# Queues of VectorE and TensorE reordered at both ends of a differential attention, with thirty unread products in TensorE's waits

**Profile.** How to read it: one execution, slowest core, us unless ns; L and a number is a source line. 1 busy time by engine, 2 the same in 40 slices (tenths; PEclk the granted TensorE clock), 3 DMA queues, 4 the chain that set the end, 5 groups by cost and what they waited for, 6 DMA issues and landing times. The chain is left out here.

```text
span 851.2 us, 16296 instructions
## 1 busy us (share of the span) xinstructions
PE 671.1 (79%) x4710; PEld 502.5 (59%) x4710; DVE 504.2 (59%) x1434; ACT 312.1 (37%) x742; POOL 336.9 (40%) x348
## 2 busy tenths in 40 slices
PE   4889999657888888857675888888548878889758
PEld 1346576646777777645443555555437767767536
DVE  3666675575555555416848688888655545546315
ACT  2544543231333333340131677775212333333310
POOL 2000101004777777751121232210115777777740
PEclk9999999766999999989795899999657999999969
DMA  9993000033888884349896000000113888884348
GB/s 303 299 348 104 0 0 1 1 124 92 250 258 262 264 264 155 118 176 384 213 310 220 2 2 1 2 3 1 38 45 115 271 244 260 253 239 148 113 173 331
DMA packets 130181, 135.84 MB, mean 160 GB/s; under 512 B 10793, under 2 KB 117242, under 8 KB 128083
## 3 DMA queue, kind: packets, MB, share of 16 engines
q1 hardware_dynamic: 115794, 94.04, 35.0%
q0 software_dynamic: 14336, 41.17, 15.7%
HBM read 98.21 MB, written 37.75 MB: 160 GB/s over the span
## 5 line engine op out<-in xcount | busy, mean ns | idle before, releaser
L1060 POOL DMA_INDIRECT moe_xg<-xn_rows,moe_row x128 | 140.3, 1096 | 119.8 <-issue 104.8
L1067 POOL DMA_INDIRECT y_rows<-moe_y,moe_y_row x128 | 135.0, 1055 | 40.1 <-issue 33.0
L1139 PE MATMUL moe_bank<-all_ring,moe_xgT 128*128 (+1 forms) x512 | 148.5, 414 | 0.0
L1235 ACT ACTIVATE moe_y<-moe_bank,moe_weight 128x256 f32<-128x256 f32 x128 | 60.7, 474 | 147.4 <-DMA y_rows<-moe_y,moe_y_row 142.8
L1350 DVE TENSOR_TENSOR moe_h<-moe_act_g,moe_bank 128x128 f32<-128x128 f32 x128 | 36.8, 287 | 111.1 <-ACT moe_act_g L1222 109.6
L1139 PEld LDWEIGHTS moe_bank<-all_ring,moe_xgT 128*128 128x128 f32 x512 | 95.2, 207 | 7.7
L2008 DVE TENSOR_REDUCE diff_neg_max<-diff_p_a 128x2 f32<-128x512 f32 x128 | 82.4, 687 | 22.9 <-PE diff_p_a L1640 22.2
L1120 PEld LDWEIGHTS moe_bank<-all_cb,moe_hot 128*128 128x128 bf16 x1024 | 78.9, 161 | 20.7 <-DVE moe_hot L1318 19.9
L1120 PE MATMUL moe_bank<-all_cb,moe_hot 128*128 128x2 bf16 x1024 | 78.5, 198 | 15.8 <-DVE moe_hot L1318 14.9
L1318 DVE TENSOR_TENSOR moe_hot<-all_cb,both_pos 128x1024 bf16<-128x1024 bf16 x128 | 87.8, 690 | 2.4 <-PEq L86 1.7
L1154 PE MATMUL moe_bank<-all_ring,moe_hT 128*128 (+1 forms) x256 | 81.4, 401 | 8.9 <-ACT moe_hT L1228 8.7
(11 more groups left out here) (280 smaller groups left out, 1173.5 us busy)
## 6 DMA issues: line engine op xcount, KB each, us to landing
all_ring<-in_L_ffn_w_gate_dram SPq DMA_DIRECT2D x128, 128.0 KB
all_ring<-in_L_ffn_w_up_dram SPq DMA_DIRECT2D x128, 128.0 KB
all_ring<-in_L_ffn_w_down_dram SPq DMA_DIRECT2D x32, 512.0 KB
y_rows<-all_zero SPq DMA_DIRECT2D x2, 8192.0 KB, 26.5
all_ring<-y_rows SPq DMA_DIRECT2D x16, 1024.0 KB, 11.7
moe_xg<-xn_rows,moe_row POOLq DMA_INDIRECT x128, 3.8
y_rows<-moe_y,moe_y_row POOLq DMA_INDIRECT x128, 4.5
all_x<-ttn_a_hidden_states_dram SPq DMA_DIRECT2D x2, 512.0 KB, 4.1
```

The costliest lines, as they stand in the source:

```text
L1060: pool.indirect_dma_start(xg[k + j][:, :], None, table[:, :], bass.IndirectOffsetOnAxis(ap=row[k // FIN][:, j:j + 1], axis=0), bounds_chec ...
L1067: pool.indirect_dma_start(g.y_rows[:, :], bass.IndirectOffsetOnAxis(ap=y_row[k][:, 0:1], axis=0), y[k % NY][:, :], None, bounds_check=TOK ...
L1139: last = pe.matmul(p_gu[k % 2][:, 0:2 * F], xgT[k % 2][:, c, :], g.ring[:, ds(slot, 1), c * 2 * F:(c + 1) * 2 * F].rearrange("p e f -> p ( ...
L1235: act.activation(y[k % NY][:, :], p_y[k % 2][:, 0:D], ACT.Copy, scale=weight[k][:, 0:1]).then_inc(s.y_ready, 1)
```

**Old kernel.**

- median of 3 runs: 852.37 us (852.14 to 854.66)
- profiled execution: 853.22 us, span 851.2 us
- TensorE matmul busy: 671.1 us (79%)
- VectorE busy: 504.2 us (59%)
- ScalarE busy: 312.1 us (37%)
- GpSimd busy: 336.9 us (40%)
- mean granted TensorE clock: 0.902
- largest DMA shares of the chain that ended last: y_rows<-moe_y 4%, moe_xg<-xn_rows 3%, all_ring<-y_rows 2%

**Reference program.**

```python
x = x + attn_a(layernorm(x), ...)
x = x + moe(layernorm(x), ...)
x = x + attn_b(layernorm(x), ...)      # here
x = x + moe(layernorm(x), ...)         # its routing is computed here too

# attn_b, 32 half heads of width 8 for q and k, 16 heads of width 16 for v
q, k = rope((x @ Wq.T).reshape(b, t, 32, 8)), rope((x @ Wk.T).reshape(b, t, 32, 8))
v = (x @ Wv.T).reshape(b, t, 16, 16)
o1 = softmax(q1 @ k1.T * scale) @ v
o2 = softmax(q2 @ k2.T * scale) @ v
attn = o1 - lam * o2
attn = attn * rsqrt(mean(attn * attn) + EPS) * gamma * (1.0 - LAMBDA_INIT)
return attn.reshape(b, t, 256) @ Wo.T

# routing
probs = softmax(x2 @ gate_w.T)
top_w, top_i = top_k(probs, 8)
pos = position of each (token, expert) among the tokens of the expert
```

**Patch.** At the head: TensorE now sums half of the outputs for all 8 tiles, not 6; VectorE normalizes the first two pairs of tiles before it rotates any tile, and the last pair before it rotates tiles 4 to 7; the subtraction that gives the lower parts of the first sequence moves from VectorE to GpSimd; 2 of the 8 groups of the first sequence are transposed before the rounds and 6 in the rounds of the first pass; the waits before the first round are now inside the rounds. At the tail: the turns and logits of the routing for the first token pairs move into the last pass, VectorE's choices and weights are reordered, and the positions of two pairs are computed before the last output turn. `spare_products` multiplies the identity with constants into a PSUM bank whose content nothing reads: 6 products at the head, 14 and 10 at the tail.

```diff
...
 LAG = 11
-HALVES = 6
+HALVES = 8
 VROW = AH * (2 * HD + 1) + 15
...
 FREE_AT = tuple(next(d for d in range(1, 17) if RING_OF[(k - d) % 16] == RING_OF[k]) for k in range(16))
-FIRST_SPLIT = (2, 3)
+FIRST_GROUPS = 2
 SQUARE_LIMIT, SQUARE_SCALE = 2.0 ** 64, 0.0625
...
     last.then_inc(done, 1)
+def spare_products(pe, g, bank, count):
+    for _ in range(count):
+        pe.matmul(bank[:, 0:2 * P], g.ident, g.cf[:, 0:2 * P], start=True, stop=True)
 LOADS_INC = 16 * (2 * LOAD + 1)
...
         y_bank = (p_a[1], p_a[2], p_a[1], p_b[1])
-        turn_bank = (p_a[0], p_b[0], p_a[0], p_b[0])
-        logit_bank = (p_a[2], p_b[2], p_a[2], p_b[2])
-        p_pos = p_a[1]
+        turn_bank = (p_a[0], p_a[0], p_a[0], p_b[0])
+        logit_bank = (p_a[2], p_a[1], p_a[2], p_b[2])
+        p_pos = p_w
         ident = g.ident
...
         pv_ready = [m.sem(f"pv_ready{k}") for k in range(4)]
-        def first_groups(n):
-            k = n - (NT - NG // 2)
-            return range(2 * k, 2 * k + 2) if k >= 0 else ()
         def parts_of(out, kind):
...
                 pool.memset(max_parts[:, :, :, :, :], 0.0).then_inc(s.parts_zero, 1)
-                for n in range(NT):
+                def add_turned(n):
                     pool.wait_ge(s.turn_step, 3 * n + 3)
                     pool.tensor_tensor(qk[:, :, n, :], qk[:, :, n, :], turn[n % 2][:, :, :], ALU.add).then_inc(s.qk_ready, 1)
+                def first_lower(kind):
+                    high, low, src = split_parts(0, kind)
+                    pool.wait_ge(s.split_step, kind + 1)
+                    pool.tensor_tensor(low, src, high, ALU.subtract).then_inc(s.split_ready, 1)
+                for n in range(4):
+                    add_turned(n)
+                for kind in range(2):
+                    first_lower(kind)
+                for n in range(4, NT):
+                    add_turned(n)
                 def sequence(b, first=False, last=False, end=False):
...
                         pe.wait_ge(s.split_ready, 2)
-                        if group >= 2:
-                            pe.wait_ge(s.splitT_ready, group - 1)
                     else:
...
                     pe.wait_ge(ln.xnT_ready, n // 2 + 1)
-                    for group in first_groups(n):
-                        if group < 2:
-                            pe.wait_ge(s.x_ready, HALVES)
-                        split_turn(0, group, p_t[group % 2])
                     if n >= 2:
...
                     last.then_inc(s.v_proj, 1)
+                spare_products(pe, g, vs[1], 6)
                 half_of(0)
...
                 project(0)
-                half_of(4)
                 project(1)
                 turn_xn(1)
+                half_of(4)
                 half_of(5)
...
                 turn_xn(2)
+                half_of(6)
+                half_of(7)
                 project(4)
                 project(5)
+                pe.wait_ge(s.x_ready, HALVES)
+                for group in range(FIRST_GROUPS):
+                    split_turn(0, group, p_t[group])
                 turn_xn(3)
...
                         with_a, with_b = not end, not (first and r < LAG or end and r >= LAG)
+                        if first and r == 1:
+                            pe.wait_ge(s.turn_step, 3 * (NT - 1))
+                        if first and r == LAG:
+                            pe.wait_ge(s.turn_step, 3 * NT)
                         if with_a:
...
                             if r == 12 and first:
-                                pe.wait_ge(s.maxT_ready, 1)
+                                pe.wait_ge(s.splitT_ready, NG)
                             elif r == 12:
...
                             split_turn(b + 1, (r - 12) // 2, p_w)
-                        elif r < 12 and r % 2 == 0 and not (first or end):
-                            if r == 0:
+                        elif r < 12 and r % 2 == 0 and not end:
+                            if first:
+                                if r == 0:
+                                    pe.wait_ge(s.v_ready, NT)
+                                elif r < 10:
+                                    pe.wait_ge(s.splitT_ready, r // 2 + 2)
+                                else:
+                                    pe.wait_ge(s.maxT_ready, 1)
+                            elif r == 0:
                                 pe.wait_ge(s.splitT_ready, NG * b + 2)
...
                         elif r == 9 and not end:
-                            if not first:
-                                pe.wait_ge(s.splitT_ready, NG * b + 7)
+                            pe.wait_ge(s.splitT_ready, NG * b + 7)
                             turn_max(b, 0)
...
                                 project_o(2)
-                pe.wait_ge(s.turn_step, 3 * NT)
-                pe.wait_ge(s.v_ready, NT)
-                pe.wait_ge(s.splitT_ready, NG)
+                                route_turn(pe, rt, g, 0, turn_bank[0])
+                            if r == 9:
+                                route_logits(pe, rt, g, 0, logit_bank[0])
+                                route_turn(pe, rt, g, 1, turn_bank[1])
+                            if r == 11:
+                                pe.wait_ge(g.x_step, g.x_steps + 3)
+                                route_logits(pe, rt, g, 1, logit_bank[1])
+                            if r == 12:
+                                route_turn(pe, rt, g, 2, turn_bank[2])
                 sequence(0, first=True)
...
                 sequence(BATCH, end=True)
-                pe.wait_ge(rt.xn_ready, 2)
-                pe.wait_ge(s.oT_ready, 3)
-                route_turn(pe, rt, g, 0, turn_bank[0])
-                route_turn(pe, rt, g, 1, turn_bank[1])
-                pe.wait_ge(g.x_step, g.x_steps + 2)
-                route_logits(pe, rt, g, 0, logit_bank[0])
-                route_logits(pe, rt, g, 1, logit_bank[1])
-                route_turn(pe, rt, g, 2, turn_bank[2])
+                pe.wait_ge(rt.exp_ready, 2)
+                route_logits(pe, rt, g, 2, logit_bank[2])
+                pe.wait_ge(s.part_ready, 4 * BATCH + 4)
+                route_positions(pe, rt, g, 0, p_pos)
+                route_positions(pe, rt, g, 1, p_pos)
+                spare_products(pe, g, logit_bank[3], 14)
                 turn_o(3)
-                for j in (0, 1):
-                    pe.wait_ge(rt.chosen_ready, j + 1)
-                    pe.wait_ge(rt.exp_ready, 2 * j + 2)
-                    if j == 0:
-                        route_logits(pe, rt, g, 2, logit_bank[2])
                 project_o(3)
-                pe.wait_ge(g.x_step, g.x_steps + 3)
-                for j in range(3):
-                    route_positions(pe, rt, g, j, p_pos)
+                route_positions(pe, rt, g, 2, p_pos)
+                spare_products(pe, g, logit_bank[3], 10)
                 route_turn(pe, rt, g, 3, turn_bank[3])
...
                             copy_split(b + 1, (r - 13) // 2, p_w)
-                        elif r % 2 == 1 and r < 12 and not (first or end):
+                        elif r % 2 == 1 and r < 12 and not end:
                             copy_split(b, (r + 3) // 2, p_w)
...
                             copy_oT({3: 0, 4: 1, 7: 2}[r])
+                        if end and r in (9, 10):
+                            route_copy(act, rt, r - 9, turn_bank[r - 9])
                         if not (first and r < LAG or end and r >= LAG):
...
                 def copy_v(n):
-                    for group in first_groups(n):
-                        copy_split(0, group, p_t[group % 2])
                     act.wait_ge(s.v_proj, n + 1)
...
                 for j in range(NT // 2):
+                    if j == 3:
+                        for group in range(FIRST_GROUPS):
+                            copy_split(0, group, p_t[group])
                     norm_turn_scalar(act, ln, xnT, (banks[0], banks[1]) * 2, [j])
...
                 sequence(BATCH, end=True)
-                route_copy(act, rt, 0, turn_bank[0])
-                route_copy(act, rt, 1, turn_bank[1])
+                route_copy(act, rt, 2, turn_bank[2])
+                route_exps(act, rt, 0, logit_bank[0])
                 squares_of(BATCH - 1)
-                route_exps(act, rt, 0, logit_bank[0])
                 route_exps(act, rt, 1, logit_bank[1])
-                route_copy(act, rt, 2, turn_bank[2])
                 copy_oT(3)
...
                         dve.tensor_tensor(tmp[:, :, :, :, i], pair[:, :, :, :, 1 - i], sin, ALU.mult).then_inc(s.turn_step, 1)
-                    if n in FIRST_SPLIT:
-                        kind = FIRST_SPLIT.index(n)
-                        high, low, src = split_parts(0, kind)
-                        if kind == 0:
-                            dve.wait_ge(s.qk_ready, 2)
-                        dve.tensor_scalar(high.bitcast(I32), src.bitcast(I32), HI_MASK, None, ALU.bitwise_and).then_inc(s.split_step, 1)
-                        dve.wait_ge(s.split_step, kind + 1)
```

(35 more changed lines are left out.)

**Forecast.** At the head TensorE and VectorE take turns, neither full; with the new order TensorE sets its end. From 852.4 us, 12 us less at the head and 5.5 us less at the tail gives 835 us, range 830 to 842.

**Outcome.** The kernel now needs 1.0% less time.

The changed kernel took 844.4 us (median of 6 executions, 837.75 to 846.02) beside 852.31 us for the kernel before. The ratio is 0.9895, with an interval of 0.9862 to 0.9929. The forecast was 835 us with a range of 830 to 842 us. The spread is wide: of ten timed executions of this kernel (six here, four in the first experiment) two took 837.8 and 837.3 us, and eight took 843.2 to 846.6 us. The execution whose trace was taken first is one of the two short ones, so its span of 835.7 us flatters the change; a second trace, of an execution of 845.05 us, is used beside it.

A forecast was written before the change was run, and what follows sets the result against it.

The forecast's parts named there:

- The head: Start of the attention: normalizing before rotating, GpSimd's subtractions and moved transposes end it 12 to 13 us sooner; 12 taken.
- TensorE's own work: Head: 39.7 us plus two half sums of about 2.4 us each, less about 3 us of transposes: 41.5 us.
- VectorE, said to fall well under 37.9 us: Head: VectorE's busy time drops well below 37.9 us, so TensorE sets the end there.
- The tail: End of the attention: about 7 us gained, less 1.5 us for routing inside the last sequence: 5.5 us.
- unread products keep TensorE's clock up: Tail: fast clock saves about 1.8 us in the projection, 0.5 us in the turn, 1 us in the last routing.
- VectorE's roots start earlier: Tail: first two choices overlap the last outputs, so VectorE reaches the last root about 3 us sooner.
- the routing inside the last pass: Tail: routing now sits in the last sequence and delays the final outputs, costing 1.5 us.
- The rounds: Scores between head and tail, 123 us: moved transposes cost little; no term in the sum.
- the transposes moved behind the first scores: Three quarters of the split transposes, put where VectorE's maxima set the pace: they cost little.
- the clock as the way to the other side: Scores: grant falls from 0.90 to about 0.75, adding 20 us, about 855 us; slower given 0.02.

The follow-up runs named there:

- the first experiment: The changed kernel run once more, with nothing altered, for a second trace; 845.04 us (4 executions), ratio 0.9886 to the kernel before.
- tail alone: The kernel before with only the tail and its 24 unread products changed, the head left as before; 849.5 us, ratio 0.9960.
- no products: The whole change without its thirty unread products; 841.84 us, ratio 0.9876 to the kernel before.
- rounds filled: The whole change plus unread products in rounds 1 to 10 of the first pass, four in odd and one in even rounds; 836.9 us, ratio 0.9854.

**Why the prediction was wrong: both ends gained about what was forecast, the rounds between them lost 2 us in one trace and 8 us in the other.**

The forecast was 835 us, in a range of 830 to 842: 12 us less at the head of the attention, 5.5 us less at its tail, nothing in the rounds of scores between them. Measured were 844.4 us. The main cause is TensorE's clock, which is at half speed early in the rounds. In the trace of an execution of the usual kind (845.05 us) it came back to full speed only 48 us into the rounds, after TensorE had begun to set their pace, and no longer 27 us into them, as before the change; that alone cost 6.1 us.

**The head: the size right and a little more, in part by luck.** The reasoning was that TensorE and VectorE took turns there, that the new order takes VectorE off the path, and that TensorE's own work (41.5 us from about 13 us into the head on, with 2 us of waits) then sets the end. From the first instruction of the attention to the first maximum of the scores it was 68.2 us and is 54.7 and 54.8 us in two traces: 13.4 us less, with TensorE busy for 49.1 us of it. From 13 us into the head on, TensorE was busy for 36.9 and 38.1 us in the two traces, and not 41.5, at a clock of 0.96 and 0.92 where it had been 0.88; its idle time there was 4.9 and 3.9 us, and not 2. The two errors partly cancel. VectorE, said to fall well under 37.9 us of work there, was still busy for 35.5 and 34.4 us, and it was not as far off the path as was said. The two subtractions in the kernel before, when VectorE did them:

```profile
412.59 2.17 DVE L1990 TENSOR_TENSOR diff_split<-diff_qk,diff_split 128x1024 f32<-128x1024 f32 x1
416.66 2.17 DVE L1990 TENSOR_TENSOR diff_split<-diff_qk,diff_split 128x1024 f32<-128x1024 f32 x1
```

In the changed kernel, VectorE and GpSimd at the same time, and TensorE's waits behind it:

```profile
414.37 2.40 DVE L2010 TENSOR_SCALAR diff_split<-diff_qk 128x1024 int32<-128x1024 int32 x2
416.69 5.38 DVE L1970 TENSOR_TENSOR all_ring<-all_ring 128x512 f32<-128x512 f32 x2
422.10 0.42 DVE L1975 TENSOR_TENSOR all_x<-diff_p_b,all_ring 128x256 f32<-128x256 f32 x1
422.44 1.14 DVE L1970 TENSOR_TENSOR all_ring<-all_ring 128x512 f32<-128x512 f32 x2
...
416.18 5.60 POOL L1552 TENSOR_TENSOR diff_split<-diff_qk,diff_split 128x1024 f32<-128x1024 f32 x2
...
424.09 1.09 PE L1596 MATMUL diff_p_b<-all_cf,diff_split 128*128 128x128 f32 x8 [0.89 <-DVE all_x L1975]
427.45 0.63 PE L190 MATMUL diff_p_a<-all_cf,both_xn 128*128 128x128 f32 x4 [2.27 <-DVE both_xn L175]
```

The two subtractions moved to GpSimd last from 416.18 to 421.8 us, and the pair of additions that VectorE has in that time takes 5.38 us; the same pair right behind takes 1.14 us. The move thus gave back 4.2 of the 4.3 us that it took from VectorE (two subtractions of 2.17 us each before). Right behind it TensorE waits 0.89 and 2.27 us for VectorE's sums and normalized rows, so part of this lies on the path. The prediction gave this no price. The Trainium skill's page "SBUF — State Buffer", section "Who interferes with whom", says that a VectorE instruction with two inputs in SBUF contends with a GpSimd instruction that reads SBUF; by that rule the additions, which read both inputs from the buffer of rows, have to wait for GpSimd's subtraction, and the trace agrees (5.38 against 1.14 us).

**The tail: right for what the products do, about right in sum.** The reasoning was that unread products keep TensorE's clock up for the last turn, projection and logits (3.3 us), that VectorE's roots start earlier, and that the routing inside the last pass costs 1.5 us; net 5.5 us. From the last maximum to the positions it was 58.8 us and is 52.2 us in both traces of the changed kernel: 6.6 us. From the last output turn on it is shorter by 4.3 us (16.9 to 12.6 us) in every trace with the new tail. The projection went from 3.73 to 1.99 us, the turn from 1.12 to 0.60 us; without the thirty products they took 3.54 and 1.12 us, and this part 16.0 us, so 3.4 of the 4.3 us are the products'. Ahead of that turn the gain depends on the clock too: 2.3 us in these two traces, and -0.8 to 0.2 us in the three traces (tail alone, no products, rounds filled) in which 7 us at half clock fell there. So the earlier roots and the price of the routing inside the last pass were not separated. With only the tail changed the kernel took 849.5 us beside 852.8 us, 0.40% less (interval 0.22 to 0.58%).

**The rounds: the step that failed.** The prediction said that the transposes moved behind the first scores cost little because VectorE sets the pace there, and gave the rounds no term in its sum. They were 124.6 us long, and are 126.7 us in a trace of an execution of 837.8 us, 132.9 us in one of 845.05 us, the usual kind. Two costs lie in that:

- 2.1 us up to the first maximum of the second sequence (30.0 to 32.1 and 32.2 us). It is nearly the same in both traces. All kernels without unread products in the first pass that have the moved transposes show 31.9 to 32.2 us, those without them 30.0 and 30.1. This is the price of the six groups of transposes and of the waits that moved with them, which no run takes apart: "little" but not nothing.
- 6.1 us right behind it, and this is the main cause of the missed range. TensorE's granted clock falls to the lower level, 1.2 GHz, 2 to 4 us into the rounds in every trace of a kernel without unread products in the first pass, also before the change. It matters only when it comes back. In the traces with the old head it was back 27 and 28 us behind the first maximum, before the second sequence; with the new head 30, 34, 48 and 48 us behind it. Up to the second sequence half clock costs little: VectorE and TensorE wait for each other in turn there, and with 16 us less of half clock (and unread products in its place) the stretch took 30.8 us and not 32.1, and in the kernel before 28.4 and not 30.0, about 0.1 us for each microsecond. From there on TensorE sets the pace, and the same 202 matmuls took 16.70 us at a clock of 1.00, and 22.70 us where the mean clock was 0.66.

The size follows from how much of the half-clock time lies behind the start of the second sequence, about 32 us into the rounds: none of it in the three traces that were back by then (27, 28 and 30 us) gives 16.6 or 16.7 us for the next sixteen maxima, 2.6 us give 17.8 and 17.9, 9 us give 20.1 (with the first pass filled, its second sequence began at 30.8 us), 16 us give 22.7 and 22.8. That is 0.37 to 0.46 us for each microsecond. The ends of that scale, 16.7 and 22.7 us, are two traces of one and the same kernel, with the same 202 matmuls and 13.3 us of work for VectorE; in their rows nothing but the clock differs.

The sum by the second trace: 13.4 and 6.6 us won, 2.2 and 6.1 us lost, and 3.6 us lost ahead of the attention, in a part that the change does not touch and that varies from 377.1 to 381.7 us over all traces; 8.1 us, where the spans differ by 8.0 (851.2 and 843.2 us). Without those 3.6 us this execution too would have come out just inside the range. But the first trace begins the attention as late (381.4 us), and its execution took 837.8 us: what parts the two is the 6.2 us of the rounds.

The prediction did name the clock as the way to the other side: a grant of 0.75 and not 0.90 over all the rounds, for 20 us. The direction was right. The size was not, as only 16 of the 44 us at half clock fell where TensorE sets the pace, and the grant over the rounds as a whole was 0.83 (0.55 for 32.2 us, 0.66 for 22.7 us, 1.00 for 78.0 us). And it was left to a chance of 2% and got no term in the sum, though it belonged there: in eight of ten executions the time was 843.2 us or more. That the clock was already at half for 24 us of the rounds before the change, and so could come back later, the prediction did not consider.

**What decides when the clock comes back stays open.** Two theories fell: the mixtures did not take the loss, and holding more matmuls in the first pass was not it. Filling the first pass with unread products cut the half-clock time in the rounds to about 20 us (27, 31 and twice 44 us in the traces of the new head without it) in the one trace taken, and the kernel took 836.9 us (835.3 to 843.0) beside 851.3; the same fill before the change shortened that time as well (24 to 10 us) and moved the rest to later rounds, and won nothing (854.4 us beside 851.3, interval of the ratio 0.9998 to 1.0053). In all eight traces TensorE had no idle time in the last 3 us before this return. But in the long trace it had as good as none from 468.0 to 473.9 us (5.89 of 5.90 us busy), and the clock rose only at 484; so what it did just before the return is known, and what holds the clock down until then is not. The Trainium skill's page "TensorE: Matmul & The Clock Gate", section "What's actually happening", says that the clock follows how busy TensorE has been of late and has two levels, and that the same kernel leaves the lower one after a different count of matmuls from run to run. The traces agree with the two levels and the variation (back at 466 in one, at 484 in the other); here the difference is 18 us, and 6 us of the kernel.

**What to carry to other kernels.**

When a change makes one stage denser or moves work out of it, ask not only what each stage costs at its present clock, but where the half-clock time behind it will end: it is cheap where TensorE is not alone in setting the pace (about 0.1 us for each microsecond here) and dear as soon as it is (about 0.4). Here 13.4 us were won at the head and 6.1 us were lost 32 us later, in rounds whose instructions had not changed. Where the executions of a kernel fall into groups (837.5 and 845 us here), one trace shows only one of them: cut two traces at the same marks and compare the stretches before explaining either.

**What the hardware showed that was not expected.**

- The return to 2.4 GHz came 24 to 44 us after the fall in kernels without unread products in the first pass, with TensorE busy for 57 to 92% of each 10 us once 10 us into the rounds. Just before it TensorE had no idle time, but not every such stretch was followed by it. The long trace, a stretch without the return and the last 3 us before it at 484.3 us, then the last 3 us before it in the short trace (stretch, length, busy times, clock, DMA):

```profile
468.00:473.90 5.90, 5.89 (x46) 3.45 (x46) 2.60 (x6) 2.98 (x7) 0.00 (x0) 0.50 0.01 3
481.30:484.30 3.00, 3.00 (x30) 1.51 (x27) 1.76 (x4) 1.25 (x3) 0.46 (x1) 0.50 0.03 5
...
462.90:465.90 3.00, 3.00 (x24) 1.40 (x22) 0.74 (x2) 1.18 (x3) 0.78 (x2) 0.50 0.01 3
```

- VectorE's addition of two SBUF operands went from 1.14 to 5.38 us for a pair while GpSimd's subtraction ran (5.60 us for two), so work moved from VectorE to GpSimd gave back nearly all that it took off.
- Six unread products at the head ran at half clock for 5.46 us, from 381.47 us, and held up the first half sum, for which VectorE waited 4.32 us, although the rows were there at 384.03 us. The clock then stayed up from 388 to 428 us without a break, where before the change it fell twice in that time (at 405 and 419 us). But that is not owed to these products: without them, in the same order of work, it was up from 386 to 423 us without a break as well, and the first half sum was there 6.7 us after the start of the head (8.1 and 6.9 us with them).
